# Attention and routed FFN on one core: first FFN chunk from a table of its own, last tokens placed by one-hot products, results loaded in halves

## The chip, the cores and the metric

One core of a Trainium2 chip. The metric is device time in microseconds (us) of one execution. Engines are called TensorE (PE in the profile, its weight loads PEld), VectorE (DVE), ScalarE (ACT), GpSimd (POOL) and SyncE (SP, which here only issues DMAs).

## The reference, cut to what matters

Input x is (2, 1024, 128): 2048 tokens of 128. One attention layer with 16 heads of 8, then a routed FFN; each is followed by a layer norm of input plus output.

```python
attn = softmax(q @ k.T * scale) + rel_bias      # 16 heads of 8
x = layernorm(x + layernorm(attn @ v) * gamma + beta)
logits = x @ Wr.T                               # 8 experts, top 2, softmax of the two
sort_idx = argsort(idx_flat)                    # 4096 (token, choice) pairs by expert
perm = x[sort_idx // 2]
chunks = perm.reshape(8, 512, 128)              # 8 chunks of 512 sorted rows
h = gelu(einsum('ecd,edf->ecf', chunks, W1)); eo = einsum('ecf,efd->ecd', h, W2)
out = zeros.at[sort_idx // 2].add(eo * w_sorted)
x = layernorm(x + out)
```

Chunk e holds sorted rows 512e to 512e+511, whatever their expert: chunk boundaries and expert boundaries differ. So a chunk is complete only once all tokens are routed.

## The kernel before, in words

**Attention.** 20 units: five iterations (`ITS`) of four head groups each. Iterations 0 to 2 have 4 token tiles of 128, iterations 3 and 4 have 2; iterations 0 and 1 are batch 0, the others batch 1. In a unit TensorE makes scores for 8 key chunks (line 768), ScalarE their exponentials (645), TensorE the value products (779). Between chunks TensorE does small jobs (`behind`): at chunk 1 of a full unit it turns the output of the unit before (`turn_outputs`, 797), which VectorE must have copied out of PSUM (`copy_unit`, 1224).

**Norms of an iteration** happen during the four units of the next one. At its first unit VectorE does `center(it)`, `first_norm(it)`, `second_norm(it)`, then `read_unit` (copy and read the unit itself), in that order in full iterations. Both norms need an inverse root from POOL (`inverse_roots`, 556), which waits for VectorE's `var_ready` and signals `rstd_ready`. At the third unit the ranks of the tokens in their experts come out (`take_ranks`), with `row_idx`, the row that each (token, choice) has in a DRAM table.

**The table.** `by_rank` has 8 x 2112 rows of 130 numbers: x, destination and weight. It is filled with zeros early (lines 543 to 545) and written by indirect DMAs of POOL, one for each choice and tile (578), after each iteration. An expert's rows stand together, experts 2112 apart, so sorted order is "with gaps". A gather takes 4 successive rows for each of 128 partitions; where such a block runs over the end of an expert, the first three rows of the next are copied behind it: `heads_old` (first three rows of each expert, read back by SyncE), `head_hit` (those of the last tokens, one-hot, 1009), `heads`, `head_sel` (1014), `tail_rows`, written by a last scatter (586).

**Hand-over.** After the last unit: norms of iteration 4, ranks, four scatters, the tail scatter, then POOL waits for all of them to land and issues 8 gathers (594), one per chunk, by `slot_row` (VectorE, 1446). TensorE is given filler products (`keep_clock_up`, 725) while it waits.

**FFN.** For each chunk: `turn_rows` (transposes into PSUM, 979), a copy (1451; for half of chunk 0 on ScalarE, 701), `first_product` (992), GELU (705), `second_product` (997), weighing on VectorE (1454) and four scatters by slot into `by_slot` (600). `first_product(0)` is cut in two with `turn_rows(1)` between; after that the order is first product c+1, turn c+2, second product c. SyncE loads the weights of a chunk when the products of two chunks before have freed the buffers (453, 456).

**End.** `by_slot` is read back in four loads by SyncE (462), each of 4 tiles of tokens. TensorE adds the two results of a token onto x in PSUM (1079); for quarter 2 VectorE first adds the two (`ADDED`, 1476), which leaves TensorE one product. VectorE makes statistics per quarter (1245, 1249, 1251), POOL the roots (614), ScalarE the output (714), SyncE stores.

Of the kernel before, what the change touches and what calls it, by code (L numbers as in the profile page):

```python
# [67 lines left out]
CONST_STEPS = 26  # L68
# [31 lines left out]
def build(nc, x_rows, x_t, w_qkv_t, bias_toeplitz, bias_last, gamma, beta, wr_t, w1, w2, out):  # L100
    ctx = ExitStack()
    with ctx:
# [10 lines left out]
        by_rank = nc.dram_tensor("by_rank", (NE * NR, ROWF), F32, kind="Internal").ap()  # L113
        by_slot = nc.dram_tensor("by_slot", (2 * N, E), F32, kind="Internal").ap()
# [84 lines left out]
        head_sel = sb("head_sel", [P, NP])  # L199
        tail_rows = sb("tail_rows", [NP, ROWF])  # L200
# [17 lines left out]
        y_g = [xt_sb[:, (2 + i) * CHUNK:(3 + i) * CHUNK].rearrange("p (t d) -> p t d", d=E) for i in range(2)]  # L218
        spare = probs[:, 2 * FC:, :].rearrange("p r n -> p (r n)")
# [15 lines left out]
        rank_zeroed = sem("rank_zeroed")  # L235
        maxima_zeroed = sem("maxima_zeroed")
# [80 lines left out]
        slots_loaded = [sem(f"slots_loaded{i}") for i in range(4)]  # L317
# [7 lines left out]
        y_added = sem("y_added")  # L325
# [34 lines left out]
        SUMS = [(0, ST, 0), (ST, ST, 1), (2 * ST, ST, 2), (3 * ST, ST // 2, 3), (3 * ST + ST // 2, ST // 2, 6)]  # L360


        ADDED = [2]
# [36 lines left out]
        def _(sp):  # L400
# [60 lines left out]
            for i in range(4):  # L461
                sp.dma_start(slots[:, ST * i:ST * (i + 1), :], slot_rows[:, ST * i:ST * (i + 1), :]
                             ).then_inc(slots_loaded[i], 16)
# [11 lines left out]
        def _(pool):  # L475
# [31 lines left out]
            for k in range(2):  # L507
# [11 lines left out]
                                channel_multiplier=0, allow_small_or_imprecise_dtypes=True))  # L519
            step(nc.gpsimd.memset(carry[:], 0.0))  # L520
# [36 lines left out]

            for it, (_, first, nt) in enumerate(ITS):
# [11 lines left out]
                pool.wait_ge(pay_copied, it + 1)  # L570
                pool.wait_ge(rows_ready, it + 1)
# [4 lines left out]
                for k in range(2):  # L576
                    for t in range(first, first + nt):
                        pool.indirect_dma_start(out=by_rank, in_=pay[k][:, t, :], in_offset=None,  # L578
                                                out_offset=bass.IndirectOffsetOnAxis(ap=row_idx[:, k, t:t + 1], axis=0)
                                                ).then_inc(rows_sent, 16)  # L580
# [8 lines left out]
            pool.wait_ge(slots_known, 1)  # L589
# [3 lines left out]
            for c in range(NE):  # L593
# [24 lines left out]
        def _(act):  # L618
# [74 lines left out]
            nc.scalar.copy(heads[:], SLOTS[5][0:NH, 0:ROWF]).then_inc(heads_copied, 1)  # L693
            act.wait_ge(tails_ready, 1)
            nc.scalar.copy(tail_rows[:], SLOTS[4][0:NP, 0:ROWF]).then_inc(tails_copied, 1)

            act.wait_ge(const_step, CONST_STEPS)
            nc.scalar.activation(act_spare[:], ones[:, 0:1], ACT.Gelu)
# [21 lines left out]
        def _(pe):  # L720
# [253 lines left out]
            def turn_rows(c):  # L974
                pe.wait_ge(gathered[c], 16)
                for t in range(BLOCK):

                    at = 1 if c == 0 and t < BLOCK // 2 else c % 2
                    last = nc.tensor.transpose(bank[:, at, t * P:(t + 1) * P], xg[c][:, t, 0:E], ident[:])  # L979
                    if c == 0 and t == BLOCK // 2 - 1:  # L980
                        last.then_inc(half_turned, 1)
# [29 lines left out]
            last.then_inc(heads_ready, 1)  # L1011
            pe.wait_ge(sel_known, 1)
# [3 lines left out]
            pe.wait_ge(tails_copied, 1)  # L1016
            keep_clock_up(6)
# [507 lines left out]
```

## Time and profile before

| | us |
|---|---|
| three runs | 367.35, 367.50, 367.92 (median 367.5) |
| profiled execution: time | 368.07 |
| profiled execution: span | 366.1 |
| TensorE, ScalarE busy in the span | 333.6, 272.1 |
| VectorE, POOL busy | 134.7, 110.3 |
| mean granted TensorE clock | 0.979 of full |

Times in the rows are from the span's start. The engines' busy shares are averages over stages that differ: attention up to about 256, hand-over to about 281, FFN to about 340, end. The chain of waits tells which engine ended the waiting at each point.

### The profile page before, as it was taken

To read this page: it belongs to the slowest core of one execution; us is meant where nothing else is said; L and a number is where in the kernel's file an instruction comes from. 1 tells how busy PE (TensorE), PEld (TensorE's weight loads), DVE (VectorE), ACT (ScalarE), POOL (GpSimd) and SP (SyncE) were. 2 spreads that over 40 slices of the span, in tenths; PEclk is the share of its full clock that TensorE was granted. 3 is DMA by queue.
4 is the path that set the end of the run, shared out by engine and by line. 5 is a ranking of instruction groups with operands and counts; after the bars stand their busy time and mean duration, and the time that the engine had idled before them with its cause. 6 is when DMAs were issued, how large, how long until landed. Compare 5 with 4: busy or idle time off the path is not lost.

```text
span 366.1 us, 6776 instructions
## 1 busy us (share of the span) xinstructions
PE 333.6 (91%) x2750; PEld 133.5 (36%) x2753; DVE 134.7 (37%) x507; ACT 272.1 (74%) x328; POOL 110.3 (30%) x133
## 2 busy tenths in 40 slices
PE   7789999999999999999999999999378999999770
PEld 4322222222222222122222344343124667779430
DVE  4761116447734223513110742433650122322052
ACT  2699999999999999999999999999121333222014
POOL 9300260001500340200070205404256145557422
PEclk9999999999999999999999999999959999999997
DMA  4858529920270013300010000000004333222253
GB/s 137 214 164 229 131 101 377 386 99 2 59 191 18 23 38 109 99 0 3 0 53 9 2 2 31 31 3 24 9 30 138 126 112 126 94 95 87 60 205 115
DMA packets 21340, 34.14 MB, mean 93 GB/s; under 512 B 2685, under 2 KB 15100, under 8 KB 21180
## 3 DMA queue, kind: packets, MB, share of 16 engines
q1 hardware_dynamic: 15548, 16.24, 15.3%
q0 software_dynamic: 5328, 16.73, 13.5%
q10 hardware_dynamic: 432, 0.72, 0.6%
q8 instruction: 22, 0.36, 0.4%
q14 instruction: 10, 0.08, 0.1%
HBM read 13.12 MB, written 14.27 MB: 75 GB/s over the span
## 4 chain that ended last, share of the span: by engine, by line
ACT 50%; PE 34%; DMA 6%; DVE 4%; issue 2%; POOL 2%; SPq 1%; ACTq 0%; DVEq 0%; POOLq 0%
ACT probs L645 49%; PE bank L779 8%; PE s L997 7%; PE s L992 7%; PE s L768 5%; SPq L382 1%; DVE stats L1245 1%; DMA q_all<-part 1%; DMA wqkv_sb<-in_w_qkv_t 1%; DMA v_aug<-by_slot 1%; PE bank L810 1%; POOL by_rank L578 1%; PE bank L979 1%; PE bank L997 1%; DMA xg<-by_rank,slot_row 1%
## 5 line engine op out<-in xcount | busy, mean ns | idle before, releaser
L645 ACT ACTIVATE probs<-s 128x1024 f32<-128x1024 f32 x256 | 236.2, 1168 | 2.6 <-PE s L768 1.7
L779 PE MATMUL bank<-probs,v_aug 128*16 128x512 f32 (+1 forms) x1280 | 134.8, 511 | 0.6 <-ACT probs L645 0.3
L578 POOL DMA_INDIRECT by_rank<-pay,row_idx x32 | 31.2, 976 | 82.2 <-DVE pay L1337 74.0
L768 PE MATMUL s<-q_all,toep 64*128 64x256 bf16 (+1 forms) x384 | 45.9, 311 | 2.7 <-ACT probs L645 0.2
L768 PE MATMUL s<-q_all,k_all 64*128 64x512 bf16 x256 | 40.8, 382 | 3.3 <-DMA q_all<-part 1.0
L779 PEld LDWEIGHTS bank<-probs,v_aug 128*16 128x16 f32 x1280 | 24.4, 95 | 47.3 <-issue 40.4
L600 POOL DMA_INDIRECT by_slot<-xt_sb,meta_to x32 | 30.7, 960 | 27.7 <-DVE xt_sb L1454 20.3
L705 ACT ACTIVATE probs<-s 128x512 f32<-128x512 f32 x28 | 16.7, 597 | 29.1 <-PE s L992 29.1
L556 POOL TENSOR_TENSOR rstd<-var_eps,expo 128x4 f32<-128x4 f32 (+1 forms) x10 | 9.0, 899 | 81.8 <-DVE var_eps L1251 81.8
L768 PEld LDWEIGHTS s<-q_all,toep 64*128 64x128 bf16 x384 | 13.2, 94 | 47.6 <-ACT probs L645 37.8
L997 PE MATMUL s<-w_g,probs 128*128 128x128 f32 x224 | 26.3, 275 | 0.0
L997 PEld LDWEIGHTS s<-w_g,probs 128*128 128x128 f32 x224 | 25.7, 192 | 0.1
L992 PE MATMUL s<-xt_sb,w_g 128*128 128x512 f32 x56 | 25.3, 594 | 0.2 <-DVE xt_sb L1451 0.2
L768 PEld LDWEIGHTS s<-q_all,k_all 64*128 64x128 bf16 x256 | 8.9, 93 | 41.0 <-ACT probs L645 34.3
L1230 DVE RECIPROCAL rden<-bank 128x16 f32<-128x16 f32 (+1 forms) x20 | 4.8, 238 | 48.0 <-PE bank L797 48.0
L714 ACT ACTIVATE pay<-s,shift,rstd 128x128 f32<-128x128 f32 x14 | 5.2, 459 | 18.5 <-DVE shift L1484 18.3
L1224 DVE COPY out_t<-bank 128x512 f32<-128x512 f32 (+1 forms) x20 | 11.6, 581 | 19.0 <-PE bank L779 18.6
L1451 DVE COPY xt_sb<-bank 128x512 f32<-128x512 f32 (+1 forms) x8 | 5.3, 658 | 29.9 <-PE bank L979 29.9
L992 PEld LDWEIGHTS s<-xt_sb,w_g 128*128 128x128 f32 x56 | 10.1, 190 | 10.7 <-issue 10.0
L725 PE MATMUL s<-q_all,ones_bf 128*128 128x512 bf16 x32 | 9.7, 446 | 3.4 <-DVE var_eps L1251 2.2
L797 PE MATMUL bank<-ident,out_t 128*128 128x128 f32 x64 | 11.4, 290 | 0.6 <-DVE out_t L1224 0.6
L797 PEld LDWEIGHTS bank<-ident,out_t 128*128 128x128 f32 x64 | 6.6, 140 | 12.2 <-issue 10.2
(206 smaller groups left out, 296.0 us busy)
## 6 DMA issues: line engine op xcount, KB each, us to landing
by_rank<-xg POOLq DMA_DIRECT2D x1, 8580.0 KB, 27.5
w_g<-in_w SPq DMA_DIRECT2D x16, 256.0 KB, 3.1
q_all<-part SPq DMA_DIRECT2D x24, 128.0 KB, 6.0
toep<-in_bias_toeplitz SPq DMA_DIRECT2D x1, 2048.0 KB, 10.1
v_aug<-by_slot SPq DMA_DIRECT2D x4, 512.0 KB, 5.4
toep<-part SPq DMA_DIRECT2D x12, 128.0 KB, 2.4
k_all<-part SPq DMA_DIRECT2D x9, 128.0 KB, 2.8
xb<-in_x_rows POOLq DMA_DIRECT2D x1, 1024.0 KB, 7.4
```

Of the source, the lines that this page charges most:

```text
L556: nc.gpsimd.tensor_tensor(rstd[:, 0:n], var_eps[:, 0:n], expo[:, 0:n], ALU.pow).then_inc(rstd_ready, 1)
L578: pool.indirect_dma_start(out=by_rank, in_=pay[k][:, t, :], in_offset=None, out_offset=bass.IndirectOffsetOnAxis(ap=row_idx[:, k, t:t + 1] ...
L600: pool.indirect_dma_start(out=by_slot, in_=y_g[c % 2][:, t, :], in_offset=None, out_offset=bass.IndirectOffsetOnAxis(ap=meta_to[:, c, t:t ...
L645: return nc.scalar.activation(probs[:, at:at + GROUP, :], GROUPS[g % BUFS], ACT.Exp, scale=SCALE)
L705: nc.scalar.activation(h_t[c % 2][:, f, :], SLOTS[f], ACT.Gelu).then_inc(gelu_done, 1)
L725: nc.tensor.matmul(slot, ones_bf[:], q_all[:, 0, LOW], start=True, stop=True)
L768: last = nc.tensor.matmul(GROUPS[g % BUFS][:, j, i * nt * P:(i + 1) * nt * P], k_set[b][rows, pair, c * P:(c + 1) * P], q_all[rows, pair, ...
L779: last = nc.tensor.matmul(bank[OW * hh:OW * hh + VW, u % 2, 0:nt * P], v_aug[:, b * KC + c, h * VW:(h + 1) * VW], probs[:, at, i * nt * P: ...
L797: last = nc.tensor.transpose(bank[:, i, st * P:(st + 1) * P], out_t[i][:, st * P:(st + 1) * P], ident[:])
L992: nc.tensor.matmul(SLOTS[f], w1_g[c % 2][:, f * P:(f + 1) * P], xg_t[c % 2], start=True, stop=True).then_inc(hidden_ready, 1)
L997: last = nc.tensor.matmul(slot[:, t * P:(t + 1) * P], h_t[c % 2][:, f, t * P:(t + 1) * P], w2_g[c % 2][:, f, :], start=(f == 0), stop=(f = ...
L1224: nc.vector.tensor_copy(out_t[i][:, 0:nt * P], bank[:, i, 0:nt * P]).then_inc(out_copied, 1)
```

## The change

- A second DRAM table `first_rows` with x alone (128 numbers a row), for chunk 0 only. POOL fills it with zeros after the scatters of iteration 0, from the same zero tile as the first fill.
- Every iteration but the last sends its rows to it too (28 more scatters, both choices from `pay[0]`). They are placed in the following iteration: `BETWEEN` says how many behind the first and how many behind the second inverse root; the rest follow behind the copy of `pay`. Two of the last of them go at the end of iteration 3's turn. Ahead of those behind a root stands a wait for the table's fill.
- The last 256 tokens are not sent to it. VectorE makes arrays of 128 x 512 with a one for the column that a token takes in chunk 0 (`placed_at`, both choices added), and a third for the head rows of experts (`heads_at`); TensorE multiplies the rows with them into PSUM, and the gathered rows are added to that by four products with the identity.
- In POOL's last turn the gather of the second table comes behind two of the four scatters. The first two gathers from `by_rank` are those of chunks 1 and 0; chunk 0's still brings destination and weight.
- VectorE's steps to `slots_known` come first, the arrays next, then the steps to `sel_known` and `tails_known`.
- TensorE: `first_product(0)` whole, then `second_products(0)` with `turn_rows(1)` in its middle, then `first_product(1)` with `turn_rows(2)` in its middle.
- ScalarE loads the GELU table before it copies the tail rows.
- End: six loads by slot (four of 2 tiles, two of 4); quarters 0 and 1 are added and their statistics made by halves; VectorE's addition for quarter 2 goes to TensorE.

```diff
+            step(nc.gpsimd.iota(place[:], pattern=[[1, BLOCK], [BLOCK, P]], base=0, channel_multiplier=0,
...
+            def send_first(rows):
+                for k, t in rows:
+                    pool.indirect_dma_start(out=first_rows, in_=pay[0][:, t, 0:E], in_offset=None,
+                                            out_offset=bass.IndirectOffsetOnAxis(ap=row_idx[:, k, t:t + 1], axis=0)
+                                            ).then_inc(first_sent, 16)
+            BETWEEN = {1: (0, 0), 2: (2, 2), 3: (1, 4), 4: (1, 0)}
...
             for it, (_, first, nt) in enumerate(ITS):
+                rows = rows_of(it)
+                held = rows_of(it - 1)[2 if it == LAST else 0:] if it > 0 else []
                 for k in range(2):
                     pool.wait_ge(var_ready, it * 2 + k + 1)
                     settle(pool)
                     inverse_roots(nt)
+                    if it > 0:
+                        pool.wait_ge(first_zeroed, 16)
+                        send_first(held[:BETWEEN[it][k]])
+                        held = held[BETWEEN[it][k]:]
...
+                send_first(held)
                 pool.wait_ge(rows_ready, it + 1)
...
+                for k, t in rows[:2]:
+                    send(k, t)
+                if it == LAST:
+                    pool.wait_ge(slots_known, 1)
+                    pool.wait_ge(first_sent, 2 * LAST_TOKENS * 16)
+                    pool.indirect_dma_start(out=first_xg, out_offset=None, in_=first_rows,
+                                            in_offset=bass.IndirectOffsetOnAxis(ap=slot_row[:, 0:1], axis=0)
+                                            ).then_inc(first_gathered, 16)
+                for k, t in rows[2:]:
+                    send(k, t)
+                if it == 0:
+                    for half in range(2):
+                        pool.wait_ge(k_loaded[1][half], 96)
+                    pool.dma_start(first_rows.rearrange("(p f r) d -> p f (r d)", p=P, r=BLOCK),
...
+                                   ).then_inc(first_zeroed, 16)
+                if it == LAST - 1:
+                    send_first(rows[:2])
...
-            pool.wait_ge(slots_known, 1)
             pool.wait_ge(rows_sent, 2 * NT * 16)
             pool.wait_ge(tails_sent, 16)
-            for c in range(NE):
+            for c in [1, 0] + list(range(2, NE)):
...
+            def place_rows(rows, at, first):
+                held = at.rearrange("p t n -> p (t n)")
+                for i, cols in HALVES:
+                    nc.tensor.matmul(bank[:, i, cols], rows, held[:, cols], start=first, stop=False, skip_group_check=True)
+            def turn_first_rows():
+                pe.wait_ge(first_gathered, 16)
+                for t in range(BLOCK):
+                    cols = slice(t * P, (t + 1) * P)
+                    last = nc.tensor.matmul(bank[:, HALVES[t // 2][0], cols], first_xg[:, cols], ident[:],
+                                            start=False, stop=True, skip_group_check=True)
...
+            keep_clock_up(4)
+            for t in range(LAST_TILES):
+                pe.wait_ge(placed, t + 1)
+                place_rows(pay[0][:, LAST_TOKENS + t, 0:E], placed_at[t], t == 0)
+            pe.wait_ge(heads_placed, 1)
+            place_rows(heads_old[:, 0:E], heads_at, False)
             pe.wait_ge(sel_known, 1)
             pe.wait_ge(heads_copied, 1)
...
-            pe.wait_ge(tails_copied, 1)
-            keep_clock_up(6)
-            pe.wait_ge(rows_sent, 2 * NT * 16)
-            keep_clock_up(6)
-            pe.wait_ge(tails_sent, 16)
-            keep_clock_up(12)
-            turn_rows(0)
+            turn_first_rows()
             keep_clock_up(2)
-            first_product(0, range(FC // 2))
-            turn_rows(1)
-            first_product(0, range(FC // 2, FC))
+            first_product(0, range(FC))
...
+                    if c == 0 and t == BLOCK // 2:
+                        turn_rows(1)
...
-            for c in range(NE - 2):
+            second_products(0)
+            first_product(1, range(FC // 2))
+            turn_rows(2)
+            first_product(1, range(FC // 2, FC))
+            for c in range(1, NE - 2):
...
                 if u == 8:
                     dve.wait_ge(bias_ready, 4)
+                    dve.wait_ge(const_step, CONST_STEPS)
+                    own(nc.vector.tensor_tensor(head_t[:, 0], head_at[:], tail_is[:], ALU.mult))
+                    own(nc.vector.tensor_reduce(head_j[:], head_t[:, 0], AX_X, ALU.add))
...
+                        ins = nc.vector.tensor_scalar(head_place[:, t], place[0:NH, t], 1.0, head_in[0:NH, t:t + 1],
+                                                      ALU.add, ALU.mult)
...
+            for t in range(LAST_TILES):
+                ins = nc.vector.tensor_scalar(placed_at[t], place[:], sorted_at[:, 0, t:t + 1], None, ALU.is_equal)
+            own(ins)
+            for t in range(LAST_TILES):
+                nc.vector.scalar_tensor_tensor(out=placed_at[t], in0=place[:], scalar=sorted_at[:, 1, t:t + 1],
+                                               in1=placed_at[t], op0=ALU.is_equal, op1=ALU.add).then_inc(placed, 1)
...
+            nc.vector.tensor_scalar(heads_at, head_place[:], head_pos[0:NH, 0:1], None, ALU.is_equal).then_inc(heads_placed, 1)
...
-        ADDED = [2]
+        LOADS = [(i * ST // 2, ST // 2) for i in range(4)] + [(2 * ST, ST), (3 * ST, ST)]
+        SUMS = [(0, ST // 2, 0), (ST // 2, ST // 2, 5), (ST, ST // 2, 1), (ST + ST // 2, ST // 2, 4), (2 * ST, ST, 2), (3 * ST, ST // 2, 3), (3 * ST + ST // 2, ST // 2, 6)]
...
+            def statistics(src, n, at=0, half_behind=None):
                 for t in range(n):
+                    if half_behind is not None and t == n // 2:
+                        dve.wait_ge(combined, half_behind)
```

## Rows read from the trace of the kernel before

**Rows 1.** The page, part 4: shares of the chain that ended last, by line.
```profile
ACT probs L645 49%; PE bank L779 8%; PE s L997 7%; PE s L992 7%; PE s L768 5%; SPq L382 1%; DVE stats L1245 1%; DMA q_all<-part 1%; DMA wqkv_sb<-in_w_qkv_t 1%; DMA v_aug<-by_slot 1%; PE bank L810 1%; POOL by_rank L578 1%; PE bank L979 1%; PE bank L997 1%; DMA xg<-by_rank,slot_row 1%
```

**Rows 2.** ScalarE's timeline: start us, us, engine, line, operation, count, [idle before and releaser].
```profile
149.12 25.04 ACT L645 ACTIVATE probs<-s 128x1024 f32<-128x1024 f32 x27
```

**Rows 3.** POOL's timeline, same columns.
```profile
132.60 0.96 POOL L578 DMA_INDIRECT by_rank<-pay,row_idx  x1 [0.31 <-issue]
...
146.56 1.05 POOL L556 TENSOR_TENSOR rstd<-var_eps,expo 128x4 f32<-128x4 f32 x1 [13.01 <-DVE var_eps L1251]
...
150.67 1.01 POOL L556 TENSOR_TENSOR rstd<-var_eps,expo 128x4 f32<-128x4 f32 x1 [3.06 <-DVE var_eps L1251]
...
209.60 1.01 POOL L556 TENSOR_TENSOR rstd<-var_eps,expo 128x4 f32<-128x4 f32 x1 [3.14 <-DVE var_eps L1251]
...
259.62 0.72 POOL L556 TENSOR_TENSOR rstd<-var_eps,expo 128x2 f32<-128x2 f32 x1 [3.24 <-DVE var_eps L1251]
...
262.35 0.70 POOL L556 TENSOR_TENSOR rstd<-var_eps,expo 128x2 f32<-128x2 f32 x1 [2.02 <-DVE var_eps L1251]
```

**Rows 4.** Timeline of SyncE's queue, same columns.
```profile
96.86 8.25 SPq L382 DMA_DIRECT2D toep<-part  x12
```

**Rows 5.** The page, part 6: DMA issues; count, KB, us from issue to landing.
```profile
by_rank<-xg POOLq DMA_DIRECT2D x1, 8580.0 KB, 27.5
```

**Rows 6.** Windows: us; busy and (instructions) of PE, PEld, DVE, ACT, POOL; PEclk; DMA share; GB/s.
```profile
52.00:76.00 24.00, 23.90 (x220) 6.13 (x216) 12.14 (x25) 23.72 (x27) 0.00 (x0) 1.00 0.97 365
...
140.00:151.00 11.00, 10.69 (x82) 2.39 (x84) 6.89 (x31) 11.00 (x14) 1.38 (x2) 1.00 0.60 174
```

**Rows 7.** VectorE's timeline around iteration 1's second norm.
```profile
151.71 1.12 DVE L1255 TENSOR_SCALAR pay<-y_ln,mv,rstd 128x128 f32<-128x128 f32 x4 [1.22 <-POOL rstd L556]
...
153.65 0.69 DVE L1224 COPY out_t<-bank 128x512 f32<-128x512 f32 x1 [0.82 <-PE bank L779]
```

**Rows 8.** TensorE's timeline in unit 9.
```profile
157.18 0.66 PE L797 MATMUL bank<-ident,out_t 128*128 128x128 f32 x4
...
158.30 1.05 PE L779 MATMUL bank<-probs,v_aug 128*16 128x512 f32 x8
```

**Rows 9.** Windows around the end of the units, columns as in rows 6.
```profile
256.00:265.00 9.00, 3.83 (x23) 1.55 (x17) 5.58 (x31) 1.28 (x4) 2.19 (x4) 1.00 0.03 9
...
265.00:275.00 10.00, 7.00 (x26) 2.75 (x27) 5.11 (x34) 2.18 (x5) 4.84 (x5) 0.50 0.09 29
```

**Rows 10.** The page, part 5: groups; busy us, mean ns, idle before and its releaser.
```profile
L578 POOL DMA_INDIRECT by_rank<-pay,row_idx x32 | 31.2, 976 | 82.2 <-DVE pay L1337 74.0
```

**Rows 11.** Chain of waits at the hand-over: start us, us, engine, tile, line.
```profile
273.16 2.04 DMA by_rank<-tail_rows,tail_to
...
276.02 3.52 DMA xg<-by_rank,slot_row
...
280.85 1.95 PE s L992 x4
...
288.83 3.57 PE s L997 x32
...
292.41 3.44 PE s L992 x8
```

**Rows 12.** VectorE's timeline, the step that makes the gathers' rows.
```profile
271.05 0.17 DVE L1446 CAST slot_row<-slot_f 128x8 int32<-128x8 f32 x1
```

**Rows 13.** VectorE's groups by shape: busy us, mean ns, idle before.
```profile
L1138 DVE CAST part<-resid 128x512 bf16<-128x512 f32 x6 | 2.6, 426 | 0.2
```

**Rows 14.** Chain of waits at the end, columns as in rows 11.
```profile
345.60 4.07 DMA v_aug<-by_slot
...
349.71 2.00 PE s L1079 x4
...
353.36 0.59 DVE v_aug L1476
...
357.14 0.81 DVE stats L1245 x4
```

More of the change, by code:

```diff
@@ L199, in build @@
         head_sel = sb("head_sel", [P, NP])
+        place = sb("place", [P, BLOCK, P])
+        head_place = sb("head_place", [NH, BLOCK, P])
+        head_j = sb("head_j", [P, 1])
+        head_in = sb("head_in", [P, BLOCK])
+        begins = sb("begins", [P, NE])
+        sorted_at = sb("sorted_at", [P, 2, LAST_TILES])
         tail_rows = sb("tail_rows", [NP, ROWF])
@@ L235, in build @@
         rank_zeroed = sem("rank_zeroed")
+        first_zeroed = sem("first_zeroed")
+        first_sent = sem("first_sent")
+        first_gathered = sem("first_gathered")
+        placed = sem("placed")
+        heads_placed = sem("heads_placed")
         maxima_zeroed = sem("maxima_zeroed")
@@ L316, in build @@
         slots_sent = [sem(f"slots_sent{i}") for i in range(2)]
-        slots_loaded = [sem(f"slots_loaded{i}") for i in range(4)]
+        slots_loaded = [sem(f"slots_loaded{i}") for i in range(6)]
         shift_ready = sem("shift_ready")
@@ L575, in _ @@
                 settle(pool)
[L576 to L580, printed above, removed]
+                for k, t in rows[:2]:
[12 more added lines that the diff above has]
+                    pool.dma_start(first_rows.rearrange("(p f r) d -> p f (r d)", p=P, r=BLOCK),
+                                   xg[0].rearrange("p t n -> p (t n)")[:, 0:BLOCK * E].unsqueeze(1).broadcast_to([P, NE * NR // (BLOCK * P), BLOCK * E])
+                                   ).then_inc(first_zeroed, 16)
+                if it == LAST - 1:
+                    send_first(rows[:2])
             pool.wait_ge(tails_known, 1)
@@ L1070, in _ @@
             keep_clock_up(10, SLOTS[7])
[L1071 to L1078 removed]
+            for i in range(len(LOADS)):
+                pe.wait_ge(slots_loaded[i], 16)
+                for at, n, _ in SUMS[i:] if i == len(LOADS) - 1 else SUMS[i:i + 1]:
+                    for k in range(2):
                         last = nc.tensor.matmul(sum_of(at, n), ident[:], slots[:, at:at + n, k * E:(k + 1) * E],
[L1080 removed]
+                                                start=False, stop=(k == 1))
                 last.then_inc(combined, 1)
@@ L1354, in _ @@
                     dve.wait_ge(bias_ready, 4)
+                    dve.wait_ge(const_step, CONST_STEPS)
+                    own(nc.vector.tensor_tensor(head_t[:, 0], head_at[:], tail_is[:], ALU.mult))
+                    own(nc.vector.tensor_reduce(head_j[:], head_t[:, 0], AX_X, ALU.add))
+                    for t in range(BLOCK):
+                        ins = nc.vector.tensor_scalar(head_in[:, t:t + 1], head_j[:], float(t), None, ALU.is_lt)
+                    own(ins)
+                    for t in range(BLOCK):
+                        ins = nc.vector.tensor_scalar(head_place[:, t], place[0:NH, t], 1.0, head_in[0:NH, t:t + 1],
+                                                      ALU.add, ALU.mult)
+                    own(ins)
+                    own(nc.vector.tensor_scalar(head_place[:], head_place[:], -1.0, None, ALU.add))
                 if u == 7:
```

76 lines of the change are left out of this document (40 added, 36 removed).

## The prediction

> **What bounds the kernel now.** I read the chain of waits first: ScalarE's exponentials (line 645) hold 49% of the span [rows 1]. Then ScalarE's timeline: in the attention units they run back to back, 27 in 25.04 us, 0.93 each [rows 2]. Time that ScalarE loses there is lost to the end. Behind the units the chain goes through the hand-over (scatters, tail rows, gather, first product), TensorE's chunks, and the last norm. So the questions are: does the change stop ScalarE, and what do the hand-over and the end give back.
>
> **1. The zero fill of the second table.** It is issued on POOL behind the eight scatters of iteration 0. The last starts at 132.60 and takes 0.96 [rows 3], so the issue is at 133.6; the keys of batch 1 that it waits for were sent by 105.1 [rows 4]. The table is 16896 rows of 512 B, 8.65 MB. The nearest row is the fill of the first table, 520 B rows, 8.79 MB: 27.5 us from issue to landing [rows 5], with the 16 DMA engines at a share of 0.97 for 24 us at 365 GB/s [rows 6]. By bytes that is 27.1 us: it lands at 160.7 if nothing else moves. But from 140 to 151 the engines already have other work (batch 1's queries, the first weights): 11 us at a share of 0.60, or 6.6 us of all engines; by bytes, 174 GB/s for 11 us at 365, it is 5.2 [rows 6]. The fill wants all engines, so the two add: 165.9 to 167.3. I take a landing at 166.5 and keep 160.7 as the lower bound.
>
> The Trainium skill, "DMA: Bandwidth & Descriptors", section Specifications, gives some 358 GB/s as the limit of HBM for a core. By that figure the fill alone would flow for 24.2 us instead of the 23.7 that 365 makes, and the sum would be 0.5 us higher; the trace's row is the whole fill with its ends, so it stands.
>
> **2. Who waits for it.** The wait for the fill stands in every iteration but the first, behind the inverse root of the first norm, even where no copy is placed (iteration 1 places none). In iteration 1 POOL does that root at 146.56 and the second norm's at 150.67 [rows 3]; now it stands at the fill between the two. VectorE's order is: root, second norm (151.71, 1.12 us), copy of unit 8's output (153.65, 0.69) [rows 7]. TensorE turns that copy at 157.18, at chunk 1 of unit 9, ahead of further scores [rows 8]. From POOL's release to the end of the copy, with unit 8 long done, it is 0.2 + 1.01 + 0.05 + 1.12 + 0.69 = 3.0 us, so with the fill at 166.5 TensorE goes on at 169.5. ScalarE meanwhile has groups already scored, until about 158.7 (at 157.2 it is inside one and one or two more wait, 0.93 each); its next group starts 1.0 after TensorE goes on (0.66 of transposes [rows 8], then scores). Loss: 169.5 + 1.0 - 158.7 = **11.8 us**; bounds 6.0 (fill at 160.7) and 12.6 (167.3).
>
> **3. Restart.** TensorE has then stood for 12 us. The nearest row: from 256 to 265 it was busy for 3.8 of 9 us at full clock, and from 265 to 275 the granted clock was 0.50 (1.2 GHz) although it was busy for 7.0 of 10 [rows 9]. At half clock two groups cost TensorE 3.0 us (some 0.5 for scores and 1.0 for values [rows 8], doubled) where ScalarE wants 1.85. If the clock does not fall: 0. If it stays at half for 8 us: 8 x (1 - 1.85/3.0) = 3.1. Midway: **+1.5**.
>
> **4. Copies for the second table.** 28 more scatters, each 0.98 and 0.30 to the next: 36 us of POOL, where 82 us of idle stand ahead of its own scatters [rows 10]. Those between norms fit: iteration 2 has two (2.6 us) between its roots, where 3.14 are idle; the last iteration has one between 259.62 + 0.72 and 262.35 [rows 3]: free near 262.0, wanted at 262.2. Two more close iteration 3 before 259.6. Cost 0; if that cover is gone, up to 1.3 per copy, and the norm is late by it. The eleven small VectorE instructions of `head_place` at unit 8 (some 2 us) are hidden by its wait at the root and for unit 8. The `place` iota on POOL (512 columns) lies ahead of POOL's first wait for ScalarE's parts, and is hidden by that.
>
> **5. The hand-over.** Now: four scatters, the tail scatter at 273.16 (2.04 to land), the gather at 276.02 (3.52), the first product at 280.85 [rows 11]. After: `slots_known`, now at 271.2 [rows 12], comes after eleven steps behind `ends`, about 269.9. POOL has sent two rows by 270.3 and gathers the second table at 270.6; landing 3.5 later, 274.2. That alone would allow the first product at 275.3. But VectorE first makes three one-hot arrays: two comparisons and two fused operations of 512 columns on 128 partitions, one comparison on 24. Bounds of one are 0.43 (a cast of that shape [rows 13]) and 0.69 [rows 7]: two arrays stand at 272, the third at 273. TensorE then spreads them, three sets of f32 products of 512 columns, 0.86 each at full clock (first products are 8 passes in 3.44 [rows 11], two make a set) and 1.72 at half. The clock is 0.50 here now [rows 9]; with TensorE dense a little earlier I take half clock for the first set: spread by 275.3, tail product and turned rows by 276.2, first product at **276.8**, 4.0 earlier.
>
> Late next is chunk 1. `sel_known` and `tails_known`, now ahead of `slots_known`, move behind the arrays, to 274.0 and 274.9; tail rows are copied at 276.2. POOL wakes 0.8 later (as between 275.2 and 276.02 [rows 11]), scatters (2.04), wakes again, gathers (3.52): chunk 1 is there at 283.3. TensorE does first product 0 (3.44), stands 0.8 for a GELU that nothing covers any more, does half of second product 0 (3.57 for all), waits 0.5, turns chunk 1, then the other half, half of first product 1, chunk 2's turn and the rest: 289.5. The same state is reached now at 292.41 [rows 11]. Gain 2.9, or 4.5 with the clock back earlier. I take **-3.5**; bounds -4.5 and -1.0 (half clock for much of chunk 0). Later chunks do the same work as now.
>
> **6. The end.** The first load lands 4.07 after its issue and is added in 2.00 [rows 14]. A half is 256 KB: 0.7 less to land at 365 GB/s, 0.9 less to add. Its other half follows 0.9 behind, so the first quarter's statistics are done some 1.4 earlier. VectorE's addition (0.59) goes [rows 14]; that makes 1.9. But its work goes to TensorE, which adds 16 passes of 0.43, 6.9 us, from about 348.9: the last quarter can't start before 356.0, against 357.14 [rows 14]. I take **-1.2**; bounds -1.9 and 0.
>
> **Sum.** 11.8 + 1.5 - 3.5 - 1.2 = +8.6. The profiled execution had a span of 366.1 and a time of 368.07, which become 374.7 and 376.7; on the median of 367.5 it is **376.1**.
>
> **Rivals.**
> A, the other side: **the fill is in when POOL needs it.** Place: the same wait. Price: stall and restart vanish, leaving -4.7: **362.8**. It decides where the fill lands before 154.7, 21 us behind its issue, less its start about 500 GB/s. Rows 5 and 6 speak against it; for it only that 512 B rows may move better than 520 B ones. 0.07.
> B, fill and other traffic interleave for nothing: landing 160.7, stall 6.0, sum 6.0 + 1.5 - 4.7 = +2.8: **370.3**. For it: the other traffic holds a share of 0.60 at only 174 GB/s [rows 6], so part of the share may be time that another queue can use. 0.15.
> C, **the clock eats the hand-over**: TensorE waits for the arrays and the gather and works chunk 0 at half clock; first product 0 alone is then 3.44 longer. Sum +12.1: **379.6**. For it: 0.50 up to 275 [rows 9], and that most filler products of now are gone. Against: the three sets are dense work. The Trainium skill, "TensorE: Matmul & The Clock Gate", tells of a kernel whose waits for DMA put the clock back to half each time; by that rule the gain of the hand-over would be gone.
> C has 0.13.
>
> **Numbers.** Forecast 0.65, A 0.07, B 0.15, C 0.13. About 0.2% is what a measurement of this kernel can tell. All of A is faster, and of B, whose lower bound without a restart cost is 368.8, a little reaches 367.5 and under: faster 0.08, same 0.02, slower 0.90. The range leaves out A and the far sides of B and C: 370.0 to 380.5.
>
> **What would show it.** Right: POOL's second root of iteration 1 is 12 to 16 us late and released by the DMA that writes `first_rows`; ScalarE's exponentials have a hole that begins near 158; the granted clock is under 1.00 behind it; the first product stands about 4 us closer to the end of the units; the statistics of the end begin about 4.3 behind the loads' issue. Wrong: that root within 4 us of now, or ScalarE without a hole. A hole of 6 to 7 us is B; 0.50 through chunk 0 is C.

## The result and the profile after

The changed kernel takes 380.71 us, median of 4 runs (379.7 to 382.08), beside 367.71 (367.35 to 368.12) for the kernel before on the same chip: 1.0364 times as long [1.0345, 1.0383]. The forecast was 376.1, with a range of 370.0 to 380.5. The sign and the main cause came out as forecast; the time lies 4.6 above the number and just outside the range.

The profiled execution took 380.96, with a span of 379.2 against 366.1. Between four fixed points the 13.1 us of difference split without a rest:

| stretch | before | after | difference | forecast |
|---|---|---|---|---|
| start to the end of the last exponential of the units | 255.73 | 268.43 | +12.7 | +13.3 |
| from there to the issue of the loads by slot | 89.87 | 87.48 | -2.4 | -3.5 |
| from there to the last quarter's statistics | 11.46 | 12.61 | +1.15 | -1.2 |
| from there to the span's end | 9.0 | 10.7 | +1.6 | 0 |

The difference in the fourth row is all in the tail: behind the last store's issue the span goes on for 6.36 us instead of 4.73.

**The stall.** The page, part 6, has the landing of the second fill (KB, us from issue to landing; the first is as in [rows 5]):

```profile
first_rows<-xg POOLq DMA_DIRECT2D x1, 8448.0 KB, 31.0
```

and POOL's timeline shows the issue and the roots of iteration 1 (start us, us, engine, line, operation, [idle before and releaser]; the answers to [rows 3]):

```profile
133.46 1.86 POOL L634 DMA_DIRECT2D first_rows<-xg  x1
148.38 1.05 POOL L572 TENSOR_TENSOR rstd<-var_eps,expo 128x4 f32<-128x4 f32 x1 [13.05 <-DVE var_eps L1327]
164.66 1.01 POOL L572 TENSOR_TENSOR rstd<-var_eps,expo 128x4 f32<-128x4 f32 x1 [15.23 <-DMA first_rows<-xg]
```

The reader is to see the releaser of the last line. Its predecessor on the same line is released by VectorE's variance; this one by the DMA that writes `first_rows`. It starts 14.0 us later than in [rows 3], 31.2 behind the issue. VectorE stands behind it, in program order with work that has nothing to do with the norm:

```profile
165.70 1.12 DVE L1331 TENSOR_SCALAR pay<-y_ln,mv,rstd 128x128 f32<-128x128 f32 x4 [13.40 <-POOL rstd L572]
166.73 0.69 DVE L1298 COPY out_t<-bank 128x512 f32<-128x512 f32 x1
```

TensorE waits for that copy, and ScalarE for TensorE's scores. First TensorE's timeline, then ScalarE's (the answer to [rows 2]):

```profile
156.09 1.05 PE L836 MATMUL bank<-probs,v_aug 128*16 128x512 f32 x8
167.47 1.12 PE L854 MATMUL bank<-ident,out_t 128*128 128x128 f32 x4 [10.33 <-DVE out_t L1298]
```

```profile
124.16 34.30 ACT L703 ACTIVATE probs<-s 128x1024 f32<-128x1024 f32 x37
169.17 1.94 ACT L703 ACTIVATE probs<-s 128x1024 f32<-128x1024 f32 x2 [10.71 <-PE s L825]
171.97 1.94 ACT L703 ACTIVATE probs<-s 128x1024 f32<-128x1024 f32 x2 [0.86 <-PE s L825]
174.69 5.61 ACT L703 ACTIVATE probs<-s 128x1024 f32<-128x1024 f32 x6 [0.78 <-PE s L825]
```

ScalarE runs dry at 158.46 and idles for 10.71, then 0.86 and 0.78 more: 12.35 in all, in a stretch that had no hole before. The two small holes are the restart at a lower clock, which the windows show (us; busy and (instructions) of PE, PEld, DVE, ACT, POOL; PEclk; DMA share; GB/s; they answer to [rows 6, 9]):

```profile
156.00:158.00 2.00, 1.14 (x10) 0.13 (x8) 0.00 (x0) 2.00 (x3) 0.00 (x0) 1.00 1.00 375
158.00:160.00 2.00, 0.00 (x0) 0.00 (x0) 0.00 (x0) 0.46 (x1) 0.00 (x0) 0.87 1.04 410
160.00:172.00 12.00, 4.53 (x20) 1.13 (x20) 2.26 (x7) 1.97 (x3) 4.83 (x6) 0.50 0.46 162
172.00:174.00 2.00, 2.00 (x13) 0.49 (x12) 0.00 (x0) 1.91 (x2) 1.69 (x2) 0.72 0.20 66
```

**The hand-over.** The chain of waits, as [rows 11]:

```profile
281.15 1.86 PE s L1081 x8
283.01 1.82 PE s L782 x4
284.83 3.31 PE bank L1044 x12
288.14 0.33 PE s L1092 x2
288.47 1.10 PE bank L1050 x8
289.59 0.44 DVE xt_sb L1553
...
290.17 3.69 PE s L1064 x8
293.87 0.61 ACT probs L762
...
294.62 2.02 PE s L1069 x16
296.64 0.44 PE bank L1034 x4
```

Neither the gather nor the one-hot arrays end a wait here: from 281.15 it is TensorE itself, back to back. First product 0 starts 21.74 behind the last exponential, instead of 25.12. The spreading began 16.4 behind the last exponential and took 3.31, with the clock at 0.50 until 285.7 (0.50 over 279 to 285, 0.94 over 285 to 291); the forecast had it begin at about 16.1 and take 3.44. What was longer than worked out stands behind it, 2.0 us from its end to first product 0 instead of 1.5: the rows of the first table are turned by products that add to the bank (8 passes, 1.10) instead of transposes (4 passes, 0.44 in the last line shown). The line at 283.01 is the four filler products in front of the spreading. VectorE had finished the first array by about 284.3, so they held it up by some 0.5 us, an estimate from these two times.

**The end.** The chain of waits, as [rows 14]:

```profile
357.70 7.03 DMA v_aug<-by_slot
...
364.77 2.85 PE s L1153 x8
367.62 0.88 PE bank L1153 x4
...
368.52 0.90 DVE stats L1321 x4
```

and VectorE's timeline:

```profile
359.86 0.50 DVE L1321 BATCH_NORM_STATS2 stats<-s 128x6 f32<-128x128 f32 x2 [8.90 <-PE s L1153]
...
361.85 0.49 DVE L1321 BATCH_NORM_STATS2 stats<-s 128x6 f32<-128x128 f32 x2
364.72 0.49 DVE L1321 BATCH_NORM_STATS2 stats<-s 128x6 f32<-128x128 f32 x2 [2.38 <-PE s L1153]
...
366.79 0.89 DVE L1321 BATCH_NORM_STATS2 stats<-s 128x6 f32<-128x128 f32 x4 [0.79 <-PE s L1153]
```

The first statistics come 3.95 behind the loads' issue instead of 6.14, more than was forecast. Then VectorE catches up with the data and waits 2.38 and 0.79. The chain now passes through the load of the third quarter, which lands 8.82 behind the first issue, and through 3.7 us of TensorE's sums behind it.

**The tail.** SyncE's waits (line waited for, total, times, longest), before and after:

```profile
SPq L102 <- PEq L102: 2.4, 1, 2.4
```

```profile
SPq L102 <- PEq L102: 4.0, 1, 4.0
```

### The profile page after: what moved, and what is told of

Read it like the earlier page. It is cut to its first block, busy times and chain, and to the rows that moved or that the text cites. A ratio compares the mean times of both kernels' runs of the same rounds, so it can differ in the third digit from the quotient of the medians.

```text
span 379.2 us, 6852 instructions
## 1 busy us (share of the span) xinstructions
PE 337.4 (89%) x2763; PEld 137.8 (36%) x2763; DVE 139.1 (37%) x527; ACT 272.5 (72%) x328; POOL 140.7 (37%) x164
## 4 chain that ended last, share of the span: by engine, by line
PE 26%; ACT 22%; DVE 3%; DMA 2%; issue 1%; POOL 1%; SPq 0%; ACTq 0%; DVEq 0%; POOLq 0%
ACT probs L703 21%; PE s L1069 7%; PE s L1064 6%; PE bank L836 3%; DMA v_aug<-by_slot 2%; PE s L825 2%; PE s L782 1%; PE bank L1069 1%; PE s L1130 1%; PE bank L1044 1%; PE bank L1034 1%; PE s L1153 1%; PE bank L896 1%; DMA by_slot<-xt_sb,meta_to 1%; PE bank L854 1%
## 5 line engine op out<-in xcount | busy, mean ns | idle before, releaser
L825 PEld LDWEIGHTS s<-q_all,toep 64*128 64x128 bf16 x384 | 13.1, 94 | 48.2 <-ACT probs L703 37.9
L577 POOL DMA_INDIRECT first_rows<-pay,row_idx x28 | 27.5, 981 | 7.9 <-issue 6.8
L1298 DVE COPY out_t<-bank 128x512 f32<-128x512 f32 (+1 forms) x20 | 11.6, 580 | 18.2 <-PE bank L836 17.8
L1064 PEld LDWEIGHTS s<-xt_sb,w_g 128*128 128x128 f32 x56 | 10.1, 191 | 10.7 <-issue 9.8
## 6 DMA issues: line engine op xcount, KB each, us to landing
by_rank<-xg POOLq DMA_DIRECT2D x1, 8580.0 KB, 27.5
```

What stands on the lines that cost most here:

```text
L577: pool.indirect_dma_start(out=first_rows, in_=pay[0][:, t, 0:E], in_offset=None, out_offset=bass.IndirectOffsetOnAxis(ap=row_idx[:, k, t:t ...
L825: last = nc.tensor.matmul(GROUPS[g % BUFS][:, j, i * nt * P:(i + 1) * nt * P], k_set[b][rows, pair, c * P:(c + 1) * P], q_all[rows, pair, ...
L1064: nc.tensor.matmul(SLOTS[f], w1_g[c % 2][:, f * P:(f + 1) * P], xg_t[c % 2], start=True, stop=True).then_inc(hidden_ready, 1)
L1298: nc.vector.tensor_copy(out_t[i][:, 0:nt * P], bank[:, i, 0:nt * P]).then_inc(out_copied, 1)
```

## The experiments

There were fifteen runs, of fourteen kernels (best_again repeats one). All numbers of the traces in one table: the time is the median, the ratio is to the kernel before on the same chip (medians 367.56 to 367.71; the ratio is taken over the runs and can differ by up to 0.2% from the quotient of the medians), the next columns are the end of the last exponential, then first product 0 and the loads' issue behind it, the last quarter's statistics behind the loads' issue, and SyncE's wait for TensorE's queue in the tail.

| kernel | us | ratio [95%] | last exp. | product 0 | loads | last quarter | tail wait |
|---|---|---|---|---|---|---|---|
| before | 367.71 | 1 | 255.73 | 25.12 | 89.87 | 11.46 | 2.4 |
| changed | 380.71 | 1.0364 [1.0345, 1.0383] | 268.43 | 21.74 | 87.48 | 12.61 | 4.0 |
| late_wait | 367.17 | 0.9987 [0.9973, 1.0001] | 255.65 | 21.00 | 86.76 | 12.10 | 4.0 |
| late_wait_old_end | 365.89 | 0.9966 [0.9952, 0.998] | 255.33 | 20.97 | 86.70 | 11.21 | 4.0 |
| new_end_alone | 367.17 | 0.9992 [0.9981, 1.0002] | 255.18 | 25.01 | 89.76 | 12.03 | 2.4 |
| fill_25_late | 373.12 | 1.0176 [1.0136, 1.0217] | 261.01 | 21.35 | 87.06 | 12.58 | 4.0 |
| sem_pad | 367.34 | 0.9995 [0.9984, 1.0007] | 255.54 | 24.94 | 89.66 | 11.15 | 2.4 |
| filler | 366.36 | 0.9955 [0.9938, 0.9972] | 255.11 | 22.16 | 87.89 | 11.21 | 4.0 |
| late_wait_q0_end | 366.04 | 0.9946 [0.9927, 0.9965] | 255.27 | 21.02 | 86.74 | 11.98 | 4.0 |
| late_wait_q0_end_added | 365.20 | 0.9932 [0.9915, 0.9948] | 254.88 | 20.95 | 86.67 | 11.05 | 4.0 |
| fill_alone | 367.22 | 0.999 [0.998, 1.0001] | 254.73 | 24.94 | 89.66 | 11.21 | 2.4 |
| pe_pad | 368.96 | 1.0025 [1.0008, 1.0041] | 257.04 | 24.97 | 89.70 | 11.48 | 2.4 |
| fill_all_early | 368.33 | 1.0038 [1.0016, 1.006] | 255.40 | 21.33 | 87.05 | 12.00 | 4.7 |
| best_short_pe | 366.17 | 0.9964 [0.9952, 0.9976] | 255.38 | 21.53 | 87.27 | 11.09 | 4.0 |
| pool_pad | 367.60 | 1.0007 [0.9991, 1.0023] | 255.53 | 25.19 | 90.18 | 11.53 | 2.4 |
| dve_pad | 367.73 | 0.9995 [0.9975, 1.0015] | 255.61 | 25.50 | 90.25 | 11.48 | 2.4 |
| best_again | 366.34 | 0.9974 [0.9957, 0.999] | 255.76 | 20.97 | 86.69 | 10.79 | 4.0 |

Single traces differ by up to 1 us in the last exponential with nothing changed there (254.73 to 255.73), so the columns behind it, which are relative, tell more than the span.

### The wait in iteration 1

**late_wait** is the changed kernel with the wait for the fill behind what the iteration owes to others:

```diff
-                    if it > 0:
+                    if it > 1:
                         pool.wait_ge(first_zeroed, 16)
...
                 pool.wait_ge(pay_copied, it + 1)
+                if it > 0:
+                    pool.wait_ge(first_zeroed, 16)
                 send_first(held)
```

> The changed kernel with one edit: in iteration 1 POOL waits for the fill of the second table ahead of its first copies into that table, not between the two inverse roots. Theory (the wait stops the units): the second root of iteration 1 is back within 4 us of the first, ScalarE has no hole, and the units end 12 to 13 us earlier; 368.1 us. Rival (the fill's own traffic or POOL's 28 extra scatters slow the units): ScalarE keeps gaps, the units end less than half of that earlier, 374 to 380 us.

Measured: 367.17 us. In ScalarE's timeline the hole is gone, one row of exponentials from 124 to 174:

```profile
124.20 49.87 ACT L705 ACTIVATE probs<-s 128x1024 f32<-128x1024 f32 x54
```

POOL's timeline has the same wait for the same DMA, 10.14 us long, and nobody behind it:

```profile
152.49 1.01 POOL L572 TENSOR_TENSOR rstd<-var_eps,expo 128x4 f32<-128x4 f32 x1 [3.05 <-DVE var_eps L1329]
154.82 0.61 POOL L611 COPY pay<-pay 128x512 f32<-128x512 f32 x1 [1.32 <-DVE pay L1333]
165.56 1.08 POOL L577 DMA_INDIRECT first_rows<-pay,row_idx  x1 [10.14 <-DMA first_rows<-xg]
```

The fill landed as late (31.3) and moved as many bytes, so it is the wait's place that costs: 380.71 less 367.17, 13.5 us, of which the last exponential's end shows 12.8.

**late_wait_old_end** has this too, and the loads, sums and statistics of the kernel before at the end.

> As late_wait, and the end of the kernel as it was before (four loads of results, the third quarter added on VectorE, no halves). Theory (the split end costs 1.1 to its last statistics, as the traces show against each other): 1 to 1.5 us under late_wait, 366.8. If the longer tail behind the last store (1.6 us) belongs to the end too: 365.4. By the prediction (the split end gains 1.2) it would be 1.2 over late_wait, 369.3.

Measured: 365.89 us, 0.9966 [0.9952, 0.998], 1.3 under late_wait on the same chip, of which the last quarter's statistics show 0.9. So the hand-over as changed is a gain, and the changed end takes part of it back. The tail is still the longer one, so that does not belong to the end.

**fill_25_late** sends 8 of the fill's 33 parts right behind the first table's fill; 25 stay in their place, and the wait is for both:

```diff
+            pool.dma_start(first_rows[0 * P * BLOCK:8 * P * BLOCK, :].rearrange("(p f r) d -> p f (r d)", p=P, r=BLOCK),
...
-                        pool.wait_ge(first_zeroed, 16)
+                        pool.wait_ge(first_zeroed, 32)
```

> The changed kernel with its fill cut in two: 8 of 33 parts right behind the first table's fill, 25 of 33 where the whole stands now; the wait stays where it is. If the loss follows the landing one for one, the landing is some 5.5 us earlier (about 159.0), ScalarE's first hole 5.2 instead of 10.7, and the time 5 to 6 us under the changed kernel, about 375. If the loss had a fixed price (restart, clock) of more than 3 us, the time stays over 377.

Measured: 373.12 us. The late part landed in 25.2, at 158.1; from POOL's timeline and ScalarE's:

```profile
158.23 1.00 POOL L575 TENSOR_TENSOR rstd<-var_eps,expo 128x4 f32<-128x4 f32 x1 [9.39 <-DMA first_rows<-xg]
```

```profile
162.60 1.94 ACT L706 ACTIVATE probs<-s 128x1024 f32<-128x1024 f32 x2 [4.70 <-PE s L828]
165.16 1.94 ACT L706 ACTIVATE probs<-s 128x1024 f32<-128x1024 f32 x2 [0.62 <-PE s L828]
167.26 3.77 ACT L706 ACTIVATE probs<-s 128x1024 f32<-128x1024 f32 x4 [0.17 <-PE s L828]
```

POOL goes on 6.4 us earlier than in the changed kernel and the last exponential ends 7.4 earlier. The first hole is 6.0 shorter, and the restart 0.85 shorter (0.79 of small holes instead of 1.64). The stall follows the landing nearly one to one. The time fell by 7.6, more than the 5 to 6 expected, since the landing came earlier than worked out and the restart shrank with the stall.

**fill_all_early** has the whole fill behind the first one, the wait left in its place.

> The changed kernel with the fill issued right behind the first table's, and the wait left where it is. It lands about 102 us into the span, 50 us before its wait. Theory: no hole in ScalarE at 158; the keys and queries of batch 1, sent from 97 on, are held up by up to 5 us but are not wanted before 144: 367.2, as late_wait. Rival (those loads become late): a gap in the units near 144, 368 to 372.

Measured: 368.33 us, 1.0038 [1.0016, 1.006]. It landed 49.5 behind its issue, at about 101, and no wait was left. The hand-over's gain is there in its trace (loads at 87.05 instead of 89.87), yet the time is 1.2 us above late_wait. Its tail wait is 4.7, 0.7 more. Its runs spread from 367.20 to 371.26, three of the ten over 370, and the profiled one, at 367.57, is not among the slow ones. So the trace cannot show what the rest is, and it stays open.

**fill_alone** is the kernel before with the fill and nothing that uses it.

> The kernel before with the second table's fill alone, issued where the change issues it; POOL waits for it only behind all of its row scatters. Theory (the fill's traffic costs the units nothing, the wait did it all): units end as before, 367.7. If traffic costs: units later by up to 1 us. If the longer tail belongs to the fill or its table: tail 4.0 instead of 2.4, 369.3.

Measured: 367.22 us, 0.999 [0.998, 1.0001], landing 31.2. The traffic itself costs nothing that can be measured, and the tail wait is 2.4: the fill and its table alone do not lengthen the tail.

### The end

**new_end_alone** is the kernel before with the loads in halves, all sums on TensorE and the split statistics:

```diff
+        LOADS = [(i * ST // 2, ST // 2) for i in range(4)] + [(2 * ST, ST), (3 * ST, ST)]
...
-        ADDED = [2]
```

> The kernel before with the split end alone. Theory: the loads by halves deliver slower, first statistics about 2 us earlier, the last quarter's about 1 later: 368.8 us, or 370.3 if the longer tail belongs to it. By the prediction: 366.5.

Measured: 367.17 us, 0.9992 [0.9981, 1.0002]. Neither expectation held in the time: no gain, and no loss that can be measured. In the trace the last quarter is 12.03 behind the loads' issue instead of 11.46. The table has this as a difference of kinds: 12.00 to 12.61 in the five traces with the loads of both quarters in halves, 11.15 to 11.53 in the eight with the end of the kernel before. Why the time of new_end_alone does not show it is open.

**late_wait_q0_end** halves the first quarter only, all sums on TensorE; **late_wait_q0_end_added** also gives the third quarter's addition back to VectorE:

```diff
-        LOADS = [(i * ST // 2, ST // 2) for i in range(4)] + [(2 * ST, ST), (3 * ST, ST)]
+        LOADS = [(0, ST // 2), (ST // 2, ST // 2), (ST, ST), (2 * ST, ST), (3 * ST, ST)]
...
+                if q == 1:
+                    dve.wait_ge(slots_loaded[3], 16)
```

> late_wait with only the first quarter loaded and added by halves (five loads), everything added on TensorE. First statistics as early as with all halves; if the smaller pieces behind it are what delivers late, the last quarter starts about 1.2 us earlier than in late_wait: 365.9. If TensorE's additions are what holds the end, no better than late_wait: 367.2.

> As late_wait_q0_end, with the third quarter's addition back on VectorE. If landing of the last loads holds the end: as late_wait_q0_end, 365.9. If TensorE does: 0.3 to 0.9 us less, 365.3. If VectorE does: 0.6 more.

Measured: 366.04 us, 0.9946 [0.9927, 0.9965], last quarter at 11.98; and 365.20, 0.9932 [0.9915, 0.9948], last quarter at 11.05. The first is clear of late_wait's 0.9987 [0.9973, 1.0001], although its last quarter stands only 0.12 earlier in the trace. Its chain:

```profile
343.33 6.87 DMA v_aug<-by_slot
350.25 2.85 PE s L1155 x8
```

Here the third quarter lands 8.2 behind the first issue (350.20 less 342.01), and the last quarter's statistics follow 3.8 behind that. In late_wait_q0_end_added, with the same five loads, it lands 7.2 behind (341.55 is the first issue), and the statistics again follow 3.8 behind. So the 0.9 between the two traces is the landing. That TensorE has 4 passes less is not shown to be worth anything by itself: the times differ by 0.8, and the intervals of the ratios overlap. The chain of late_wait_q0_end_added:

```profile
342.86 5.92 DMA v_aug<-by_slot
...
348.81 0.69 DVE v_aug L1586
349.50 0.81 DVE stats L1327 x4
```

From there VectorE is the bound to the last quarter, without a wait.

**best_again** is the same kernel on another chip, 12 runs.

> late_wait_q0_end_added once more, unchanged, for its time: 365.2, ratio to before 0.993.

Measured: 366.34 us, 0.9974 [0.9957, 0.999]. So this version beats the kernel before on both chips, by 0.3% and 0.7%; the changed kernel, at 1.0364 on its chip, did not run on these two.

### The clock at the hand-over

**filler** is late_wait_old_end with three more filler products ahead of the tail rows:

```diff
             route_ranks(LAST)
+            keep_clock_up(3)
```

> late_wait_old_end with three filler products behind the last ranks, in TensorE's wait for VectorE. Theory (the hand-over is held by TensorE's chain at half clock): the clock is back 1 to 2.5 us earlier than 2.6 ahead of the last one-hot set, the first product 0.7 to 1.2 us earlier, 365.1 us. Rival (VectorE's arrays or the second table's gather hold it): no change, 365.9, or slower by up to 0.6 if a filler stands ahead of the counts.

Measured: 366.36 us, and first product 0 is 1.2 later behind the last exponential, not earlier. The windows of filler:

```profile
266.00:269.00 3.00, 2.47 (x11) 1.22 (x10) 2.67 (x19) 0.00 (x0) 1.12 (x2) 0.50 0.07 22
...
271.00:273.00 2.00, 2.00 (x7) 1.64 (x6) 1.86 (x8) 0.46 (x2) 1.39 (x3) 0.50 0.49 129
273.00:274.00 1.00, 1.00 (x5) 0.69 (x3) 0.65 (x5) 0.00 (x0) 0.75 (x1) 0.82 0.21 71
```

and of late_wait_old_end:

```profile
266.00:269.00 3.00, 1.74 (x8) 1.05 (x9) 2.66 (x21) 0.00 (x0) 0.96 (x1) 0.50 0.07 22
...
271.00:273.00 2.00, 2.00 (x10) 1.44 (x8) 1.89 (x8) 0.68 (x2) 1.41 (x2) 1.00 0.44 107
```

More TensorE work at half clock (2.47 us of 3 instead of 1.74) did not bring the clock back earlier here: it came back 18.2 behind the last exponential instead of 15.6. My expectation fell. The fillers did not stand in the way of other work, since TensorE's next products (the head rows of the last tokens) start 12.6 behind the last exponential in both; the 1.2 us arise behind them, where the first 8 passes of the spreading take 2.92 instead of 1.99. One trace of each does not show whether the fillers delayed the clock or the two executions differ.

### The tail

SyncE's last wait is for TensorE's queue, 2.4 us in the kernel before and 4.0 in every kernel with the changed hand-over, whether its end is the old or the new one (4.7 in fill_all_early). The edits took one suspect each, all in the kernel before but one: six unused semaphores (sem_pad), the fill and its table (fill_alone, above), 44 warm-up products instead of 24 (pe_pad), 40 small memsets on POOL (pool_pad), 24 on VectorE (dve_pad), and in the best version 8 warm-up products instead of 24 (best_short_pe). Three of them:

```diff
+        spare_sems = [sem(f"spare_sem{i}") for i in range(6)]
```

```diff
-            for _ in range(24):
+            for _ in range(44):
                 nc.tensor.matmul(bank[:, 1, 0:P], ones_bf[:], ones_bf[:], start=True, stop=True)
```

```diff
+                if it == 1:
+                    for n in range(40):
+                        nc.gpsimd.memset(pad_t[:, n:n + 1], 0.0)
```

> The kernel before with six semaphores more that nothing uses. If the longer tail behind the last store (4.0 us instead of 2.4 until TensorE's queue has closed) comes with the number of semaphores: tail 4.0, 1.6 us over before, 369.2. If it comes with the program of an engine: no change, 367.6.

> The kernel before with 44 instead of 24 warm-up products ahead of TensorE's first wait for data. If the longer tail comes with the length of TensorE's program: tail 4.0, 369.3. If not: 367.7 and 2.4.

> late_wait_q0_end_added with 8 instead of 24 warm-up products, 16 instructions fewer on TensorE. If the tail comes with the length of TensorE's program: tail 2.4 and 363.7. If not: 365.2, or up to 1 us more where the start then runs at half clock.

> The kernel before with 40 tiny POOL memsets in iteration 1, in its idle time. If the longer tail comes with the length of POOL's program (31 instructions more in the change): tail 4.0, 369.2. If not: 2.4, 367.6.

> The kernel before with 24 tiny VectorE memsets at unit 8, hidden by its waits. If the longer tail comes with the length of VectorE's program (20 instructions more in the change): tail 4.0, 369.2. If not: 2.4, 367.6.

Measured: the wait stayed at 2.4 in the four kernels derived from the one before and at 4.0 in best_short_pe. Three of the four times are not told from before; pe_pad is 1.0025 [1.0008, 1.0041], and its trace has that at the start, where the units begin behind the warm-up (last exponential at 257.04), not in the tail. The page, part 3, offered one more sign: it lists one more packet on an instruction queue in the changed kernel,

```profile
q14 instruction: 11, 0.09, 0.1%
```

against 10 before, and pool_pad has the 11 as well, with a tail wait of 2.4. So neither the count of semaphores, the second table, POOL's or VectorE's program length in these amounts, nor 16 or 20 products on TensorE moves the wait. Each was tried alone. The longer wait comes with the change less its end (late_wait_old_end has it, new_end_alone does not), and where the fill is issued moves it too (fill_all_early); which instructions do it is open.

## Why the prediction was right, and where it was not

The stall, which is most of the change, was foreseen by its mechanism. The time fell outside the range by step 6, which took the changed end for a gain of 1.2 where it cost 1.15, and by the tail, which no step looked at and which cost 1.6.

- **Steps 1 and 2, the fill and who waits.** Right. Landing: 164.5 measured, 166.5 taken. Other traffic added 3.9 us (31.0 against 27.1 by bytes), and I had taken 5.2 to 6.6. From POOL's release to TensorE's next work it was 3.0, as worked out. ScalarE ran dry at 158.46 (158.7). Its first group came 1.7 behind TensorE's restart, not 1.0, since the transposes ran at half clock (1.12 instead of 0.66). late_wait shows that this wait is the cause. That the first stretch missed by 0.6 only is partly luck: the landing came 2.0 earlier than taken, and the first group 0.7 later than worked out.
- **Step 3, restart.** Forecast 1.5. Measured: 0.86 + 0.78 of small holes, and the 0.7 just named. The Trainium skill, "TensorE: Matmul & The Clock Gate", section "HAM oscillation — how this bites in real kernels", tells of a kernel in which each wait for a DMA puts the clock back to half. The trace agrees: the granted clock was 1.00 over 156 to 158, 0.50 over 160 to 172 and 0.72 over 172 to 174.
- **Step 4, copies between norms.** Right: nothing. With the wait moved, the last exponential ends at 255.65 (255.73 before), although all 28 copies are there.
- **Step 5, the hand-over.** Right in kind, too large: 2.4 instead of 3.5 up to the loads. In late_wait product 0 starts 4.1 earlier, what step 5 gave, and the loads go out 3.1 earlier. So two terms were mis-sized. Turning the rows by 8 passes instead of 4 is 0.66 that the working left out. Where the clock comes back earlier than in the changed kernel (15.6 behind the last exponential in late_wait_old_end, 17.3 there), product 0 starts 0.8 earlier and makes this good. And from product 0 on 1.0 is given back: the working had said 4.0 less 1.1, and I then took 3.5, on the way to a bound of 4.5 that needed an early clock. The gather of chunk 1 was never late; TensorE waited 0.78 for the GELU there, as worked out.
- **Step 6, the end.** This is the step that failed: -1.2 forecast, +1.15 measured, outside its own bounds of -1.9 and 0. It was right that the first statistics come earlier (2.2) and that TensorE then has more to add. It took the six loads to deliver at the rate of four, and TensorE's 16 passes to run without a wait from 348.9. Over 359 to 363 the changed kernel's loads moved 229 to 334 GB/s, where before 348 to 352 gave 361 to 410. The third quarter landed 8.8 behind the first issue, and behind it stand 3.7 us of sums (364.77 to 368.50) that overlap nothing. TensorE stood for 1.76 us until the fourth half had landed. new_end_alone puts the loss at about 0.6 in a trace, and at no measurable time by itself; late_wait less late_wait_old_end puts it at 1.3 in the time.
- **The tail.** +1.6, not foreseen; no step of mine looked at what follows the last store.
- **Rivals.** A would have needed the fill by 154.7; it landed at 164.5. B needed a stall of 6.0 ahead of the restart; the first hole was 10.71. C gives 379.6, close to the time, but for a reason that the trace refutes: product 0 ran its 8 passes in 3.69, near the 3.44 of full clock.
- **The sum.** The misses were -0.6, +1.1, +2.35 and +1.6, 4.5 in all, which is the distance of the forecast. Three of four went the same way. Each was a gain taken at the favourable side of its bounds, or a stretch not looked at.

## What to carry to other kernels

A wait on an in-order engine belongs behind everything that other engines still want from that engine, not ahead of the first instruction that might need it: here the same wait of 10 to 15 us cost 13.5 us in one place and nothing a few instructions later. When one pass of a pipeline is started earlier by smaller transfers, work out the last one too: count the work left behind the last arrival and who does it. And read the stretch behind the last store in the trace, since a change far from it can lengthen it.

## What the runs showed of the hardware that I had not expected

- **Halved loads delivered less with the engines as busy.** One-us windows at the end; the kernel before first (columns as above, the last three are PEclk, DMA share and GB/s), then the changed kernel:

```profile
348.00:349.00 1.00, 0.00 (x0) 0.00 (x0) 0.00 (x0) 0.00 (x0) 0.00 (x0) 1.00 0.95 361
...
350.00:351.00 1.00, 1.00 (x3) 0.39 (x3) 0.00 (x0) 0.00 (x0) 0.00 (x0) 1.00 0.97 381
```

```profile
360.00:361.00 1.00, 1.00 (x6) 0.57 (x5) 0.63 (x4) 0.00 (x0) 0.00 (x0) 1.00 0.97 268
361.00:362.00 1.00, 0.79 (x4) 0.36 (x2) 0.82 (x8) 0.00 (x0) 0.00 (x0) 1.00 0.88 229
```

  At a share of 0.97 the 512 KB loads moved 381 GB/s and the 256 KB ones, with half as long a run of bytes in each partition, 268. It is no accident of one trace: all the results had landed 7.8 to 8.7 us behind the first issue in the eight traces with four loads, and 9.4 to 10.1 in the five with four of the six loads halved. Whether the length of the runs or the number of loads does it was not separated. The Trainium skill, "DMA: Bandwidth & Descriptors", section "Bandwidth", has efficiency rise with the size of a transfer (32% at 64 KB, 78% at 1 MB, issued in another way); the trace agrees in direction.
- **Loads beside a fill took nearly three times as long.** Scaled by bytes from the first fill (27.5), this one would take 27.1 us alone; beside the queries and weights it took 31.0 to 31.3 in three kernels, 3.9 to 4.2 more, where their bytes alone would have made it 5.2. The engines' share was 1.02 over 140 to 151, and the four weight loads of 256 KB issued between 150 and 156 took 12.0 us to land, where in the kernel before (issued between 144 and 147) they took 4.4. No product needs them before the hand-over, and fill_alone is no slower for it.
- **The tail wait for TensorE's queue** takes two values in these kernels, 2.4 us in seven and 4.0 in nine (and 4.7 once). It comes with the change less its end, and none of the six suspects tried moves it alone.
